# High and low parts of the shared expert's operands: moved to GpSimd, and cut in halves

## The edit

For the two shared up weights and for the x of sequences 0 and 1, GpSimd makes the high parts as well as the low parts. For sequences 2 and 3 ACT makes the high part as before, and the low part is two subtractions of half the size, each after a given round's candidates (`s_top` counts VectorE's chained operations in the search). Step numbers at which GpSimd's program places these, two splits of each later sequence and two masks are changed.

```diff
-        SHARED_WEIGHTS = [UNITS - 34, UNITS - 30]
-        SHARED_X = [UNITS - 26, UNITS - 22]
+        SHARED_WEIGHTS = [UNITS - 36, UNITS - 32]
+        SHARED_X = [UNITS - 20, UNITS - 13]
+        LOW_ROUNDS = {2: (3, 4), 3: (10, 11)}
...
             def shared_x_low(b):
 
+                wait_job(pool, "lg", b, 0)
+                if b < 2:
+                    x = xn2T[:, :, S * b:S * b + S]
+                    pool.tensor_copy(sx_hi[b][:, :, :], x).then_inc(s_sxhi, 1)
                 pool.wait_ge(s_sxhi, b + 1)
-                wait_job(pool, "lg", b, 0)
-                x = xn2T[:, :, S * b:S * b + S]
-                pool.tensor_tensor(sx_lo[:, :, S * b:S * b + S], x, sx_hi[b % 2][:, :, :].bitcast(F32), ALU.subtract).then_inc(s_sxlo, 1)
+                if b < 2:
+                    pool.tensor_tensor(sx_lo[:, :, S * b:S * b + S], x, sx_hi[b % 2][:, :, :].bitcast(F32), ALU.subtract).then_inc(s_sxlo, 1)
+                else:
+                    for c in range(DC):
+                        pool.wait_ge(s_top, 3 * LOW_ROUNDS[b][c] + 2)
+                        i = pool.tensor_tensor(sx_lo[:, c, S * b:S * b + S], xn2T[:, c, S * b:S * b + S], sx_hi[b % 2][:, c, :].bitcast(F32), ALU.subtract)
+                    i.then_inc(s_sxlo, 1)
...
                 if s in SHARED_WEIGHTS:
                     j = SHARED_WEIGHTS.index(s)
+                    if j == 0:
+                        pool.wait_ge(s_swin, 16 * 3)
+                        for kind, i in (("q", 1), ("k", 1), ("v", 3)):
+                            wait_job(pool, kind, B - 1, i)
+                        parts_made(pool, 4 * B - 1)
+                    pool.tensor_copy(sw_hi[j][:, :], sw_raw[j][:, :]).then_inc(s_sw, 1)
                     pool.wait_ge(s_sw, j + 1)
                     pool.tensor_tensor(sw_lo[j][:, :], sw_raw[j][:, :], sw_hi[j][:, :].bitcast(F32), ALU.subtract).then_inc(s_swlo, 1)
...
-                split_at = (12, 15, 38, 42) if b > 1 else (23, 27, 38, 42)
+                split_at = (12, 15, 42, 46) if b > 1 else (23, 27, 38, 42)
...
-                    if r in (24, 28, 46, 50):
-                        build_am(b, (24, 28, 46, 50).index(r))
+                    if r in (24, 28, 48, 52):
+                        build_am(b, (24, 28, 48, 52).index(r))
...
             def shared_x_high(b):
 
-                if b >= 2:
-                    act.wait_ge(s_up, 8 * (b - 1))
+                act.wait_ge(s_up, 8 * (b - 1))
                 act.activation(sx_hi[b % 2][:, :, :], xn2T[:, :, S * b:S * b + S], ACT.Copy).then_inc(s_sxhi, 1)
-
-            def shared_weight_high(j):
-
-                if j == 0:
-                    act.wait_ge(s_swin, 16 * 3)
-                    for kind, i in (("q", 1), ("k", 1), ("v", 3)):
-                        wait_job(act, kind, B - 1, i)
-                    parts_made(act, 4 * B - 1)
-                act.activation(sw_hi[j][:, :], sw_raw[j][:, :], ACT.Copy).then_inc(s_sw, 1)
...
-                if s in SHARED_WEIGHTS:
-                    shared_weight_high(SHARED_WEIGHTS.index(s))
-                if s in SHARED_X:
-                    shared_x_high(SHARED_X.index(s))
```

## The program it belongs to

```python
x = x + _L0_xattn_ref(_layernorm(x), ctx_1024, ctx_1024, adj, mask, Wq, bq, Wk, bk, Wv, bv, Wo, bo)
x = x + _L0_ffn_ref(_layernorm(x), gate_w, Wg, Wu, Wd, Sg, Su, Sd)

# _L0_xattn_ref: 4 sequences of 512, 16 heads of 16
scores = jnp.einsum('bhqd,bhkd->bhqk', Q, K) / jnp.sqrt(jnp.float32(D))
scores = scores + adj[None, None, :, :]
scores = jnp.where(mask == 0, jnp.float32(-jnp.inf), scores)
weights = jax.nn.softmax(scores, axis=-1)

# _L0_ffn_ref: 16 experts, C = 256 tokens each, of 2048
scores = jax.nn.softmax(logits, axis=-1).T
topk_weight, topk_idx = jax.lax.top_k(scores, C)
...
sg = hidden_states @ Sg.T
su = hidden_states @ Su.T
shared = jax.nn.gelu(sg, approximate=False) * su @ Sd.T
return out + shared
```

## Baseline

| | us |
|---|---|
| median of 3 runs | 737.28 (736.45 to 738.31) |
| the profiled execution, its span | 737.82, 735.9 |
| busy: TensorE, VectorE, ACT, GpSimd | 702.8, 604.8, 491.7, 242.9 |
| TensorE busy in 280 to 290, 290 to 300, 300 to 310 us | 9.86, 10.00, 8.62 |
| ACT high parts: `sw_hi` (2), `sx_hi` (4), each | 1.05 |
| GpSimd low parts: `sw_lo` (2), `sx_lo` (4), each | 2.37, 2.39 |
| GpSimd copy of 128x512, half of a part's size | 0.61 |
| VectorE: a count in the search, 128x256, from one to the next | 0.40 |
| mean granted clock of TensorE | 0.993 |

### Profiler output for the unedited kernel

One profiled execution on the slowest core, in us unless ns is written; L12 is line 12 of the kernel. 1 busy time (PEld: TensorE's weight loads), 2 busy tenths in 40 slices (PEclk: granted clock), 3 DMA queues, 4 the chain that ended last, 5 costly groups with the idle time before them and its releaser, 6 DMA issues.

```text
span 735.9 us, 14861 instructions
## 1 busy us (share of the span) xinstructions
PE 702.8 (95%) x5240; PEld 564.3 (77%) x5240; DVE 604.8 (82%) x1432; ACT 491.7 (67%) x828; POOL 242.9 (33%) x235
## 2 busy tenths in 40 slices
PE   7789999999999999899998999999999999999994
PEld 4455665656666666466676789999999999999994
DVE  4888998899789898996688968888888888888752
ACT  3688898878887899894420126666666666666641
POOL 7419607270354601401100211333333333333322
PEclk9999999999999999999999999999999999999998
DMA  7684555241461324000600157677766776777522
GB/s 259 194 218 118 151 161 133 74 131 51 141 153 50 88 45 129 11 20 1 201 29 1 60 169 231 195 210 205 205 202 200 200 200 200 200 203 205 163 44 29
DMA packets 78380, 100.80 MB, mean 137 GB/s; under 512 B 5744, under 2 KB 55280, under 8 KB 78320
## 3 DMA queue, kind: packets, MB, share of 16 engines
q1 hardware_dynamic: 72176, 91.65, 41.5%
q0 software_dynamic: 6144, 8.39, 6.5%
HBM read 82.20 MB, written 17.83 MB: 136 GB/s over the span
## 4 chain that ended last, share of the span: by engine, by line
PE 77%; DVE 10%; ACT 4%; issue 4%; POOL 1%; DMA 1%; SPq 1%; DVEq 0%; POOLq 0%; ACTq 0%
PE ps_t L1362 9%; PE ps_t L1452 8%; PE ps_t L1453 7%; PE ps_t L1454 7%; PE ps_u L1373 6%; PE ps_s L1345 5%; PE ps_s L1568 4%; PE ps_s L1569 4%; PE ps_s L1570 4%; PE ps_m L1362 3%; PE ps_u L1452 2%; PE ps_u L1454 2%; PE ps_u L1453 2%; DVE sp L1004 2%; ACT sp L827 2%
## 5 line engine op out<-in xcount | busy, mean ns | idle before, releaser
L827 ACT ACTIVATE sp<-sp,mn 128x512 f32<-128x512 f32 x256 | 181.5, 722 | 40.6 <-DVE mn L1004 39.8
L1004 DVE CUSTOM_DVE_ANT_0 sp<-ps_s,am 128x512 f32<-128x512 f32 x256 | 172.0, 684 | 26.4 <-PE ps_s L1345 25.6
L1362 PEld LDWEIGHTS ps_t<-ident,sp 128*128 128x128 f32 x776 | 91.9, 141 | 54.3 <-issue 20.7
L1362 PE MATMUL ps_t<-ident,sp 128*128 128x128 f32 x776 | 117.8, 276 | 2.5 <-DVE pt L1012 1.4
L1452 PE MATMUL ps_t<-x_hi,w_hi 128*128 128x256 f32 x384 | 110.8, 288 | 0.5 <-DVE x L1112 0.5
L798 POOL DMA_INDIRECT xg<-xn_rows,idx x32 | 41.2, 1288 | 207.0 <-DVE wt L1272 202.1
L1454 PE MATMUL ps_t<-x_hi,w_lo 128*128 128x256 f32 x384 | 108.4, 282 | 0.0
L1453 PE MATMUL ps_t<-x_lo,w_hi 128*128 128x256 f32 x384 | 108.3, 282 | 0.0
L1345 PE MATMUL ps_s<-ks,qs 96*128 96x512 bf16 x256 | 97.5, 382 | 5.6 <-DVE mn L1004 3.8
L970 ACT ACTIVATE gl<-ps_t 128x256 f32<-128x256 f32 x96 | 36.9, 385 | 80.7 <-PE ps_t L1454 79.5
L371 DVE TENSOR_TENSOR w_lo<-raw,w_hi 128x1024 fp32r<-128x1024 f32 x64 | 77.9, 1218 | 0.0
(11 more groups left out here) (260 smaller groups left out, 1549.0 us busy)
## 6 DMA issues: line engine op xcount, KB each, us to landing
raw<-in_WgT SPq DMA_DIRECT2D x32, 512.0 KB, 3.5
raw<-in_WuT SPq DMA_DIRECT2D x32, 512.0 KB, 3.6
wd<-in_WdT SPq DMA_DIRECT2D x32, 512.0 KB, 4.2
q_stacks<-parts SPq DMA_DIRECT2D x48, 128.0 KB
qs<-q_stacks SPq DMA_DIRECT2D x15, 384.0 KB, 4.4
mk<-in_mask SPq DMA_DIRECT2D x14, 256.0 KB, 5.7
k_parts<-parts SPq DMA_DIRECT2D x24, 128.0 KB
am<-in_adj SPq DMA_DIRECT2D x3, 1024.0 KB, 7.5
```

Source lines behind the costliest of these rows:

```text
L827: act.activation(sp[u % SP_RING][:, :], sp[u % SP_RING][:, :], ACT.Exp, bias=mn[:, u % SP_RING:u % SP_RING + 1], scale=-1.0).then_inc(s_ex ...
L1004: dve.tensor_tensor_reduce(sp[u % SP_RING][:, :], ps_s[u % 3][:, :], am[b % 2][:, qt, :], 1.0, LARGEST, ALU.add, ALU.min, mn[:, u % SP_RIN ...
L1362: i = pe.transpose(turn_bank[s][:, P * qt:P * qt + P], sp[(4 * h + qt) % SP_RING][:, P * kt:P * kt + P], ident[:, :])
```

## A guess before measuring

Attention was taken as paced by TensorE until VectorE stalls, the search as a loop between VectorE and TensorE. 737.3 - 3.6 (search) + 0.6 (attention) = 734.3 us, range 731.5 to 737.3 us.

## Measured

New time over old: 0.9977, so close to no change.

The changed kernel took 736.08 us (median of 20 runs, 734.56 to 737.17), the kernel before 737.15 us (20 runs beside it): a ratio of 0.9977 with a 95% interval of 0.9967 to 0.9987, so 1.7 us faster by the ratio. (The two medians are 1.1 us apart, the means, 735.97 and 737.61 us, 1.6 us.) Its profiled execution took 736.05 us, with a span of 734.3 us and a mean granted clock of 0.992.

The account below looks back on a forecast made before the run.

Parts of the forecast that it names:

- within 0.3%: Whole kernel: the outcome that its time stays within 0.3% of the kernel before, given a chance of 0.35.
- faster: Whole kernel: the outcome that the change makes it faster, given a chance of 0.57, against 0.08 for slower.
- The search: Search for each expert's tokens: halves beside counts end the stall, returning 1.9 us of idling and 1.7 us of clock, 3.6 us.
- ACT's relief: At 290 to 308 us: the four 1.05 us copies that ACT gives up buy nothing.
- The new step numbers: GpSimd's program: they pace nothing, as it waits only on semaphores long passed; later splits and masks keep their order.
- The loss in attention: Attention: four x operations lie across the whole normalisation, costing 0.6 us more on TensorE.
- The waiting of VectorE: Attention's normalisation: stalls of 3.5 to 5 us expected instead of 3.4 us.
- The two stalls: Attention, kernel before: two VectorE waits behind GpSimd subtractions, said to leave TensorE idle for 3.5 us of 300 to 320 us.
- its unfavourable case: Attention: VectorE held over 5 us, TensorE idles 2 us more, clock falls there, drop near 390 us has another cause; 740.0 us.

Follow-up runs that it names:

- x's high parts alone: The kernel before, with only the high parts of x 0 and 1 moved from ACT to GpSimd: 738.64 us against 738.64 us, ratio 1.0002 (0.9987 to 1.0016).

## Review

### Why the prediction was right, and where a step was off

The main cause of the measured 1.7 us: the change takes away a stall in the search for each expert's tokens, worth up to 4 us, and puts a stretch at the lower TensorE clock into attention, worth some 2 us. Behind both is the same thing: a VectorE operation of certain kinds with all its sides in SBUF (candidates, normalisation) doesn't end while GpSimd runs a copy or a subtraction in SBUF. With only the later two x subtractions cut in halves and placed behind the candidates, and ACT keeping all the high parts, the kernel took 734.68 us against 738.64 us (0.9945). With all of the change except that x's high parts stay on ACT it took 734.91 us, beside 736.73 us for the whole change.

The time of 736.08 us lies inside the forecast range, 731.5 to 737.3 us, but the gain is about half of the forecast 3.0 us, and "within 0.3%", which it was, had been given less chance (0.35) than "faster" (0.57). One term was too small and another taken as sure; that the time still fell inside owes something to the width of the range.

**The search was predicted to give 3.6 us, and gave 4.0 us from the profile before to those after.** Before, a GpSimd subtraction of 2.39 us started as VectorE came to a candidate operation of 0.16 us, which took 2.30 us; TensorE idled for 1.91 us and ran at the lower of its two clocks (1.2 of 2.4 GHz) for a while. Cut in two and started behind the candidates, each half takes 1.30 us beside counts that it doesn't slow (0.48 us each), and the rounds shrink from 43.46 to 39.44 us. Of this 2.3 us are the stall itself: two kernels in which the stall stood and the clock did not fall had 41.77 and 41.90 us. The other 1.7 us are the clock, which fell there in one profile of the three with the stall. The prediction took it as sure.

**ACT's relief was predicted to give nothing, and nothing showed.** With only the weights' two copies moved to GpSimd the kernel took 739.03 us against 738.64 us, a ratio of 1.0005 (0.9991 to 1.0020). What giving up x's two copies does for ACT was not measured apart from the stall that they bring on GpSimd.

**The new step numbers were predicted to delay nothing, and no delay is seen.** GpSimd waits on semaphores, not on steps. The first copy of x started at 301.11 us, directly behind the power operation that began at 300.10 us, and the weights' parts at 283.05 us, when their load had landed. The later splits and masks had no run of their own; the kernel with all of the change but x's high parts, at 0.9952 (0.9935 to 0.9969) of the kernel before, is as fast within the noise as the one with the halves alone, at 0.9945 (0.9923 to 0.9966).

**The loss in attention was predicted as 0.6 us, and was 2.2 us in one profile and 1.5 us in a second: this term was mis-sized.** The waiting of VectorE was forecast well: 3.5 to 5 us, and measured 3.9 us (1.32 + 0.95 + 2.32 us for operations that take 0.16, 0.16 and 0.41 us). TensorE's idle time, which was forecast to grow by 0.6 us, did not grow: 4.53 us before and 4.52 us after, from the late normalisation's statistics to the start of the search. (The two stalls had also been charged with all 3.5 us of idling between 300 and 320 us; with both away 0.6 us of it was left.) But four GpSimd operations back to back put the idle time in one piece of 3.16 us where there had been pieces of at most 1.53 us, and the granted clock behind it was 0.83 over 20 us instead of 1.00. That is 6.8 us at half the rate. The same matmuls took 57.18 us of busy time there instead of 54.99 us, and these 2.2 us are the loss; 6.8 us at half the rate could have cost up to 3.4 us. The prediction had this fall of the clock only in its unfavourable case. It is in all three profiles with the one-piece gap (changed twice, and x's high parts alone) and in none of the five without it. One of the five has the same four GpSimd operations back to back, 6.7 us later, so they alone don't bring the fall. The length of a gap was not varied on its own, so that it is the one piece that does is likely and not shown.

**The sum.** 3.0 us were forecast (734.3 us), 1.7 us were measured by the ratio (736.08 us), because the change takes the clock fall out of the search and brings another into attention. The mean granted clocks of the timed executions agree. A clock of c over a span means 2 x span x (1 - c) at the lower level. On one chip that was 13.8 us in the kernel before (21 executions, mean 0.9907), 8.6 us with the halves alone (6, 0.9942) and 8.4 us with the x parts started behind the normalisation (4, 0.9943); on another 12.3 us in the kernel before (15, 0.9917), 13.8 us in the changed one (10, 0.9906) and 8.3 us with x's high parts back on ACT (6, 0.9943). The 20 first executions of the changed kernel had 12.8 us. So the changed kernel spends as long at the lower clock as the kernel before, and those without the piece in attention and the stall in the search some 4 to 5.5 us less. Not all of it lies in these two places: four of the eight profiles also had a fall between 20 and 40 us. What the change keeps is about the 2.3 us of the search's stall; the rest of the way to 1.7 us is not told apart.

**What would have made it large.** With one more wait on GpSimd, so that the high and low parts of x of the first two sequences start when the normalisation has been applied, the kernel took 730.76 us against 738.64 us, a ratio of 0.9897 (0.9868 to 0.9926). The end of attention is then 3.5 us shorter than in the kernel before, since the two stalls of that kernel, 1.60 and 2.39 us long, go as well.

The Trainium skill, in SBUF — State Buffer, section "Who interferes with whom", puts the mechanism as a port pair that VectorE and GpSimd share and that one instruction holds to its end. It names VectorE instructions with two SBUF inputs, and the faster modes of copies and of `tensor_scalar` without accumulator, as those that ask for it. This case's traces agree: held were `tensor_tensor` and `scalar_tensor_tensor` with inputs in SBUF (2.30 and 0.95 us instead of 0.16 us) and `tensor_scalar` (2.39 us instead of 0.41 us), while counts with an accumulator (0.48 us), copies from PSUM (0.69 us) and operations with one of two inputs in PSUM (0.68 us) kept their times. Those with a side in PSUM were no accident of place: they ran beside GpSimd's operations for 7 us in the kernel that took 730.76 us.

One point stays open: why the same idle time of 1.91 us in the search had a fall of the clock behind it in the profile of the kernel before and none with the weights' parts alone. With x's high parts alone it was 1.97 us, without a fall. That kernel's time, 738.64 us and equal to the kernel before, although its trace is 1.7 us longer in attention, fits fewer falls in its search. Its ten timed executions fit this too: they spent 15.0 us at the lower level on average, only 1.3 us more than the kernel before, though its piece in attention alone brought 6.8 us in the profile. Where in those executions the falls were missing was not seen; the profile is one.

### What to carry to other kernels

Before work goes to GpSimd, look at which VectorE operations will run beside it: in these traces candidates and normalisations that touch only SBUF waited for the end of GpSimd's operation, while those with a side in PSUM and the counts with an accumulator didn't. Tie the start of GpSimd's work to a semaphore of the engine that it must keep clear of, as the halves were; a place in its program does nothing when the queue before it is empty. Several short gaps of TensorE cost less here than one gap of the same total, so compare the granted clock of the stretch as well as the busy time.

### What the runs showed that was not expected

- A VectorE operation on 128x4 numbers, 0.16 us by itself, took 1.60 us, and one on 128x3 took 2.30 us. The size of the waiting operation has nothing to do with its wait, which ends with GpSimd's: 304.62 against 304.60 us, 305.60 against 305.57 us, 308.15 against 307.99 us.
- GpSimd's copy of 128x1024, with one input, held VectorE as its subtraction did (0.95 us instead of 0.16 us).
- Idle times of TensorE of 3.13 to 3.17 us had the lower clock behind them in three of three profiles, idle times of 1.91 to 1.97 us in one of three. Near equal idle time (4.53 and 4.52 us) thus went with 2.2 us more of busy time for the same matmuls. In the kernel before, the fall took the rounds from about 41.8 us to 43.46 us.
